# Storing the output of a retention and mixture-of-experts block by row of sequences instead of by half

### Which function is being tuned?

```python
def block(x):                                   # (16, 256, 128) float32
    x = x + layernorm(retention(layernorm(x)))  # 16 heads of 8, decay mask, group norm, output matrix
    flat = layernorm(x).reshape(-1, 128)
    logits = flat @ router_w.T
    scores, idx = top_k(logits + router_bias, 2)
    combine = scatter(softmax(scores), idx)     # (N, 16)
    hidden = silu(gate(flat)) * up(flat)        # 16 experts of 64
    moe = sum_k combine[:, k] * down_k(hidden[:, k])
    moe = moe + shared_expert(flat)             # hidden size 128
    return x + layernorm(moe)                   # second_residual below computes this sum
```

### Which lines change?

The store loop gets an inner loop over the rows of a half. Each row has its own transfer of 64 KB, which waits only for that row's residual, and the count of `stored` goes from 32 to 64. The output in device memory is laid out as (B, R, P, D) instead of (B, P, R, D), so a partition's piece of a transfer is 512 bytes instead of 1,024; the host's transposition follows. The order of the stages on the other engines is as before.

```diff
-            down_ps0=UNITS, down_ps1=UNITS, ..., x2_done=R, stored=16)
+            down_ps0=UNITS, down_ps1=UNITS, ..., x2_done=R, stored=16 * R)
...
             for b in range(B):
-                sp.wait_ge(sems["x2_done"], upto("x2_done", b))
-                sp.dma_start(out[b], x2[b][:, :, :]).then_inc(sems["stored"], 16)
-            sp.wait_ge(sems["stored"], upto("stored", B - 1))
+                for r in range(R):
+                    sp.wait_ge(sems["x2_done"], upto("x2_done", b, r + 1))
+                    sp.dma_start(out[b, r], x2[b][:, r, :]).then_inc(sems["stored"], 16)
+            sp.wait_ge(sems["stored"], 16 * B * R)
...
-    args.append(nc.dram_tensor("result", (B, P, R, D), mybir.dt.float32, kind="ExternalOutput").ap())
+    args.append(nc.dram_tensor("result", (B, R, P, D), mybir.dt.float32, kind="ExternalOutput").ap())
...
-    return np.concatenate([ran.results[c]["result"].transpose(2, 0, 1, 3).reshape(SEQS, S, D) for c in range(CORES)], axis=0)
+    return np.concatenate([ran.results[c]["result"].transpose(1, 0, 2, 3).reshape(SEQS, S, D) for c in range(CORES)], axis=0)
```

More of the change, by code:

```diff
@@ L268, in build @@
             gate_ps=UNITS, up_ps=UNITS, c_ps=PAIRS, sil_done=UNITS, cbc_done=PAIRS,
-            down_ps0=UNITS, down_ps1=UNITS, y2_st=R, y2_mv=R, y2_c=R, y2_eps=R, x2_done=R, stored=16)
+            down_ps0=UNITS, down_ps1=UNITS, y2_st=R, y2_mv=R, y2_c=R, y2_eps=R, x2_done=R, stored=16 * R)
         ONCE = ("wq_ps", "wv_ps", "wq_sb", "wv_sum_done", "wv_done", "wk_ps", "wk_sb", "wo_ready", "wo_sb", "vps_done", "k_sb",
```

### Where does the old version spend its time?

How to read it: one execution, slowest core, us unless ns; L and a number is a source line. 1 busy time by engine, 2 the same in 40 slices (tenths; PEclk the granted TensorE clock), 3 DMA queues, 4 the chain that set the end, 5 groups by cost and what they waited for, 6 DMA issues and landing times. The chain is left out here.

```text
span 57.4 us, 1163 instructions; the slowest of 8 cores (56.6 to 57.4 us)
## 1 busy us (share of the span) xinstructions
PE 49.6 (86%) x328; PEld 42.2 (73%) x328; DVE 39.2 (68%) x125; ACT 33.3 (58%) x100; POOL 37.6 (66%) x65
## 2 busy tenths in 40 slices
PE   1999999999999939839999998999999999999200
PEld 1877979466462419729999887999899999999100
DVE  0805799999999999999693885192502556575930
ACT  4402964571364984749887984865874756492400
POOL 5999409999999999400029595587968649972000
PEclk9999999999999999999999999999999999999999
DMA  0697999920000000000000000000000000000202
GB/s 0 160 265 200 259 274 273 295 106 0 0 0 0 0 6 0 11 0 6 0 0 0 0 0 6 0 11 0 0 0 0 0 0 0 0 11 0 91 1 91
DMA packets 1158, 2.97 MB, mean 52 GB/s; under 512 B 128, under 2 KB 384, under 8 KB 1152
## 3 DMA queue, kind: packets, MB, share of 16 engines
q1 hardware_dynamic: 1152, 2.89, 17.8%
HBM read 2.63 MB, written 0.26 MB: 50 GB/s over the span
## 5 line engine op out<-in xcount | busy, mean ns | idle before, releaser
L745 ACT ACTIVATE cbc<-state 128x256 f32<-128x256 f32 x16 | 6.1, 383 | 4.8 <-PE state L593 4.6
L770 POOL TENSOR_TENSOR kv<-qk,v 128x512 f32<-128x512 f32 x7 | 7.3, 1066 | 2.2 <-ACT v L642 2.1
L469 PE MATMUL state<-kv,upto_now 128*128 128x512 f32 x16 | 8.1, 598 | 0.1
L986 DVE TENSOR_TENSOR hid<-state,part 128x256 f32<-128x256 f32 x8 | 3.4, 424 | 5.2 <-POOL part L1150 3.3
L1150 POOL TENSOR_TENSOR hid<-part,cbc 128x256 f32<-128x256 f32 x8 | 5.8, 732 | 1.6 <-ACT cbc L745 1.4
L1150 POOL TENSOR_TENSOR part<-sil,cbc 128x256 f32<-128x256 f32 x8 | 5.8, 735 | 1.5 <-ACT cbc L745 1.5
L604 PE MATMUL state<-w_down,hid 128*128 128x128 f32 x36 | 6.2, 279 | 0.0
L536 PE MATMUL state<-xm_hi,w_up 128*128 128x256 f32 x18 | 5.8, 323 | 0.0
L418 PE MATMUL state<-zeros 128*128 128x256 f32 (+1 forms) x14 | 4.6, 491 | 1.2 <-POOL zeros L1024 1.2
L593 PE MATMUL state<-comb_t,sel 128*128 128x256 f32 x16 | 5.4, 335 | 0.0
L604 PEld LDWEIGHTS state<-w_down,hid 128*128 128x128 f32 x36 | 5.1, 190 | 0.1
(11 more groups left out here) (192 smaller groups left out, 154.3 us busy)
## 6 DMA issues: line engine op xcount, KB each, us to landing
g_in<-in_gates SPq DMA_DIRECT2D x1, 584.0 KB, 8.2
u_in<-in_ups SPq DMA_DIRECT2D x1, 576.0 KB, 9.0
w_down<-in_downs SPq DMA_DIRECT2D x1, 576.0 KB, 10.1
third<-in_third SPq DMA_DIRECT2D x1, 320.0 KB, 5.8
second<-in_second SPq DMA_DIRECT2D x1, 257.0 KB, 3.7
first<-in_first SPq DMA_DIRECT2D x1, 256.0 KB, 2.7
result<-x SPq DMA_DIRECT2D x2, 128.0 KB, 1.9
```

The costliest lines, as they stand in the source:

```text
L469: mm(state[r][:, half(h)], upto_now[:, :], kv[b][r][h][:, :], start=True, stop=True).then_inc(sems["pre_ps"], 1)
L745: activate(cbc[j][:, :], bank_c[:, 0:N], Copy).then_inc(sems["cbc_done"], 1)
L770: return engine.tensor_tensor(kv[b][r][h][:, :].rearrange("p (h v u) -> p h v u", v=DH, u=DH), k.unsqueeze(2).broadcast_to([P, HH, DH, DH] ...
L986: tt(dst[:, :], bank_up[(b * UNITS + n) % 2][:, 0:N], other[:, :], ALU.mult).then_inc(up_used(b, n)[0], 1)
```

### How long did it take before?

| what | value |
|---|---|
| time, median of 3 runs | 59.41 us |
| lowest and highest run | 59.27 and 60.33 us |
| the profiled execution's own time | 59.39 us |
| its span on the slowest core (core 4) | 57.4 us |
| spans of the eight cores | 56.6 to 57.4 us |
| PE busy | 49.6 us, 86% |
| VectorE busy | 39.2 us, 68% |
| GpSimd busy | 37.6 us, 66% |
| ScalarE busy | 33.3 us, 58% |
| DMA queue q1, share of 16 engines | 17.8% |
| stores, issue to landing | 1.9 us each, 2 of 128 KB |

### What happened to the run time?

The kernel now needs 0.58% less time.

| | before | after |
|---|---|---|
| median of 20 runs | 59.40 us | 59.20 us |
| ratio to before | | 0.9942, 95% interval 0.992 to 0.9964 |
| profiled execution, slowest core's span | 57.4 us (core 4) | 57.1 us (core 5) |
| spans of the cores | 56.6 to 57.4 us | 56.3 to 57.1 us |
| DMA queue q1, share of 16 engines | 17.8% | 18.4% |

The kernel became 0.6% faster: 0.34 us by the ratio (0.0058 x 59.4), 0.21 to 0.48 us by its interval. The ratio leaves out runs in which the chip was in a slower state, one of the 20 before and three of the 20 after; the medians of all 20 differ by 0.20 us. The forecast was 59.28 us, between 59.0 and 59.65.

A forecast was written before the change was run, and what follows sets the result against it. The prediction took the one exposed store behind the last residual to bound the kernel; 59.41 us minus 0.13 us for its shorter data gave 59.28 us, between 59.0 and 59.65, with a 0.97 chance of within 2%.

The forecast's parts named there:

- Only a shorter last store can shorten the kernel: Kernel's end: everything behind 55.12 us is one exposed store, landing near 57.1 of 57.4; the last row's residual doesn't move.
- Most of the store is latency: Last store: about 1.5 of its 1.9 us are latency before and behind the data, paid by 64 KB as well.
- The saving: Last store's data: of 0.38 us of DMA busy time, 0.13 us was taken to go with the smaller store.
- the 0.19 of a halving: Last store's data: 0.38 us of DMA busy time falls by half, 0.19 us, if cost goes with the bytes.
- The price that the prediction set on the packets: Last store's data: 512-byte packets, as many as before, make the saving less than 0.19 us; 0.13 was taken.
- The base: Last store before the change: issued at 55.2 us, landing 1.9 us later, of which 0.38 us are data.
- The slack for the extra issue: SyncE, store of half 1's first row: done at 54.35, issue 0.35 us, free some 0.4 us before the last row.
- The prediction's way to a slower kernel: Kernel's end: the added store's 0.8 us preparation isn't pipelined, last store some 0.4 us late, no packet saving; about 59.8 us.

### Why was the prediction right, and where its size was off?

**The main cause is the size of the last store.** In this kernel nothing runs after the last residual but one exposed store. With half 1 alone stored by row the kernel took 0.9955 of the time before (0.9929 to 0.9981), and the tail, from the end of the last residual to the end of the span, fell from 2.23 us to 1.99 as the mean of eight cores; the full change has 1.97. With the extra early transfer kept but 128 KB in the last one, the tail was 2.14 us, and with 8 KB in it 1.82.

**"Only a shorter last store can shorten the kernel" held.** With half 0 alone stored by row the time stayed (1.0007, tail 2.17 us). The new layout with whole stores gave 1.0016 and a tail of 2.29 us.

**"Most of the store is latency" held.** A last store of 8 KB, an eighth of the last one's bytes after the change (seven eighths of that row are left unstored), still left a tail of 1.82 us; only 0.16 us of the 1.97 go with the other 56 KB. After the change the tail is 0.81 to 0.86 us from the residual's end to the first data, 0.35 to 0.43 us of moving data, 0.34 to 0.40 us from the last data to the landing, and 0.39 us from there to the end of the span; this last piece was the same on every core of every kernel. The Trainium skill, in "DMA: Bandwidth & Descriptors", section on the anatomy of one DMA, puts a transfer issued by GpSimd at about 2.0 us plus its bytes over 436 GB/s, and the fixed part mostly down to the receipt of the write. By that slope 64 KB less is an estimated 0.15 us. The traces agree on the slope: 64 KB less gave 0.16 us of tail against the 2.14 us of the kernel with the extra transfer, and 0.17 us against cores 0 to 3 of the kernel before. They don't agree on where the fixed part lies. The last stores here, issued by SyncE, took 1.7 to 2.0 us with 128 KB, 1.6 to 1.7 with 64 KB and 1.4 with 8 KB from issue to landing, and the longer wait was ahead of the first data (0.78 to 0.84 us from the issue, before and after), not behind the last (0.34 to 0.58 us).

**The saving was undersized.** The prediction took 0.13 us, below the 0.19 of a halving, since each packet would be 512 bytes and their number the same. The last burst's busy time fell from 0.39 to 0.22 us, by 0.17: nearly a halving. A transfer of 128 packets of 1,024 bytes takes 0.39 us, one of 256 packets of 512 bytes 0.45 us, so 128 additional packets cost about 0.06 us and the bytes dominate. The last data are moved about 0.18 us earlier, which is the term as it should have been. The price that the prediction set on the packets thus exists, but it took about a third off the halving where the burst shows less than a fifth.

**The base was one core's, and not all of its latency stayed.** The landing of 1.9 us was read on the slowest core, and the prediction took everything but the data, 1.5 us, as what a smaller store pays as well. Cores 0 to 3 of the same execution landed theirs in 1.7 us, as core 0 shows:

```profile
DMA to landing us min/median/max: 1.7/1.7/1.7
```

The last data had moved equally soon behind the residual on all eight cores (1.38 to 1.42 us); on cores 4 to 7 the landing alone came later, 0.44 to 0.58 us behind the last data instead of 0.34 to 0.37. The tails were 2.15 us on the first four and 2.31 us on the others (means). After the change no core had such a delay. Against the first four the change is worth 0.17 us, against all eight 0.25 us. The delay isn't bound to the size alone: with half 0 by row and 128 KB at the end two of eight cores had it (0.46 and 0.53 us), with the extra early transfer and 128 KB at the end none did (at most 0.40 us), and with half 1 alone by row one core had 0.46 us. What sets it, and whether the smaller store makes it rarer, wasn't tried. The traces thus give the gain as 0.17 to 0.25 us; the timed ratio gives 0.34 us with an interval of 0.21 to 0.48, and the medians of all runs 0.20 us. The 0.25 us lies within that interval; whether there is more than that stays open. The forecast range, 59.0 to 59.65 us, held the time before the change too, so the time alone was a weak test of it, and the mechanism is borne out by the tails.

**The slack for the extra issue held.** The store of half 1's first row was issued at 54.44 us and took about 0.33, so SyncE was free 0.4 us before the last residual ended at 55.18, and the last store was issued 0.03 us after that. The prediction's way to a slower kernel, an added store whose preparation holds up the last one by 0.4 us, didn't come: the data of the last store began 0.81 to 0.86 us behind the residual's end, as before (0.82 to 0.87). Its price was also too high by the prediction's own rows: an added store issued at about 54.4 us, with 0.8 us from issue to data, is prepared by about 55.2 us, just when the last one is issued, so that almost nothing would have been lost even then. With both rows' stores held to the end the kernel did become slower, 1.0051 (1.0016 to 1.0086) of the time before with a tail of 2.45 us, but by another mechanism: the last store is issued 0.38 us later, behind the other's issue, and its data begin 0.88 to 0.93 us behind its own issue instead of 0.78 to 0.83. The two preparations overlap but for about 0.1 us.

### What carries over to other kernels?

When a kernel ends in one exposed store, what can be had is only the data part of that store; read it from narrow windows of the DMA share before counting on more. Here 64 KB fewer at the end were worth about 0.2 us, and the 1.8 us around them stayed. Split the last store only if the earlier piece is ready well before the last one: 0.77 us ahead paid, and issuing both at the end cost. That one issue of lead (0.35 us here) would be enough is an estimate from the length of an issue; no run tried it. Read the tail on all cores: it settles effects that the time of whole runs barely resolves.

### What did the runs show of the hardware that was not expected?

**The number of packets has a small price of its own, in the issue too.** One transfer of 128 KB in 256 packets took 396 ns to issue, against 346 ns in 128 packets, its first data came 0.88 to 0.93 us behind the residual's end instead of 0.82 to 0.87, and the burst was 0.06 us longer.

**Two stores issued back to back.** The second issue took 429 ns, and 428 to 432 on all eight cores, where the first took 332 or 333. Two stores issued 0.8 us apart showed nothing of this (332 to 348 ns). The second store's data began 0.5 us behind the first's, though 0.8 us pass between an issue and its data: the preparations of two stores overlap.

**The first store by row landed late, behind a transfer of instructions.** Issued near 50.7 us it took 3.2 us on core 5 after the change, 3.0 to 3.5 us on the others, and 2.9 to 3.6 us in the two kernels with half 0 by row and a last store of 128 KB. The DMA view of core 5 from 51.5 to 52.5 us and then from 52.5 to 53.5 us, in 40 slices of 25 ns (busy tenths, then GB/s):

```profile
DMA  0012497888886422220000000000000000000000
GB/s 0 20 41 61 123 840 225 246 266 246 246 246 164 103 82 82 62 62 0 0 0 0 0 0 0 0 0 0 0 0 0 0 0 0 0 0 0 0 0 0
q8 instruction: 1, 0.02, 7.7%
```

```profile
DMA  0000000000000010200101010201001000000000
GB/s 0 0 0 0 0 0 0 0 0 0 0 0 0 0 20 0 20 0 0 20 0 20 0 20 0 20 0 20 0 0 20 0 0 0 0 0 0 0 0 0
```

The bulk had moved by 52.0 us. The second view holds eight single packets of 512 bytes (20 GB/s x 25 ns), one after another, almost a microsecond later: one sixteenth of the transfer's 128, the share of a single engine. The first view shows what kept it. Beside the store there is one packet of the queue `instruction`, 16 KB, the peak of 840 GB/s near 51.64 us; its 7.7% of 16 engines in 1 us are 1.23 us of one engine, so that it ends at 52.87 us, and the first of the eight packets starts at 52.85. The same holds on all eight cores of each of the five kernels that store half 0 by row: such a packet of 16 KB took 0.90 to 1.51 us, eight packets of the store were left over, and the first of them started within 0.02 us of the packet's end. In the three kernels that store half 0 whole, the same packet was over at least 0.77 us before that store's data, and the store landed in 1.7 to 2.0 us. So here a store of 64 KB lost over a microsecond (1.6 us of landing became 2.8 to 3.6) to what by its name is code being loaded, on one of sixteen engines. Nothing waited for it here, since half 1 was still being computed; no run moved the packet on purpose, so the cause rests on these coincidences.
